# Key scores over the whole 114-row operand stack, and a new order of work at the phase borders, in three small-head attention layers

## The chip, the cores and the metric

One NeuronCore of a Trainium2 chip runs the whole program in one launch. The metric is the device time of an execution in microseconds; the median of three runs of the kernel before is 2126.83 us (2121.86 to 2130.58).

## The reference

Four transformer layers on x of shape (4, 256, 512), float32. Each layer adds an attention of the normalised x and then a feed-forward part of the normalised x:

```
x = x + attn_l(layernorm(x));  x = x + ffn_l(layernorm(x))      # l = 0, 1, 2, 3
```

Layer 0 has 32 heads of 128. The change is in the attention of layers 1 to 3, which have 32 heads of only 16 (8 key/value heads in layers 1 and 2, 16 in layer 3):

```
q, k, v = projections of layernorm(x)        # layers 1, 2: rotary; layer 3: biases, no rotary, no output matrix
scores  = q k^T * scale;  causal mask;  softmax;  out = probs v;  out @ wo
```

Every one of the four batches of 256 tokens goes through all of this.

## The kernel before

`attention(a, sub, m, ...)` is called once each for layers 1, 2 and 3. Each engine's program is written out by hand, in order, and the engines meet in semaphores. Tokens come in two tiles of 128.

**The stack.** Heads of 16 are too small for the precision that the kernel wants in its fast float type (fp32r), so each head's query and key are laid on partitions as a stack of 114 rows: rows 0 to 63 hold mask rows (queries `fm`, keys `gm`: their product is 0 where a key may be seen and hugely negative where not), rows 64 to 111 three copies of 16 rows (high part, high part, low part of q against high, low, high of k), rows 112 and 113 minus the row maximum (high and low part) against ones. `ksT` has 384 key columns: the first 128 keys with the mask, the first 128 keys without, the second 128 keys with the mask. The mask rows are written once per stage; the 48 rows of q and k are scattered for each batch by DMAs from SP's queue (`scatter_q` three each for four groups of heads, `scatter_k` six each), which wait until the batch before has used the rows (`key_scored`).

**A batch b** (`back(b)`) has two phases.

The row phase scores queries against keys to find each row's maximum: 12 units in `ROW_ORDER` (`score`, L1309, contraction over rows 0 to 111, with the mask rows), each reduced by the vector engine (`row_maxima`, L1050, `reduce_max`). Two units alternate between PSUM banks 0-1 and 2-3. "M0" and "M1" flip the maxima (L1317), and `neg_high` (L1193) and `neg_low` (L1054) put them as shift rows into the stack, with a DMA each. Between the units TensorE also does the next batch's work: `norm_tensor` flips x (L183) at the very start, `project` (L1265) one chunk of 128 output columns per unit (5 chunks in layers 1 and 2, 6 in layer 3), `project_values` (L1275), and for the batch before `flip_output` 2 and 3 (L1376), `flip_attn` (L1384) and `output_piece` (L1392).

The key phase computes scores again, keys on partitions, so that exp gives the transposed probabilities directly. Eight units of four heads: `key_score(e)` (L1339, L1344) into banks 0-2 or 5-7, contracting over rows 64 to 113 (`rows = slice(MASK_ROWS, SHIFT + 2)`), `exps` on ScalarE (L1209, 1536 columns), `mask_prob` on GpSimd (L988: two `affine_select` that zero the future), `attend(e)` (L1364: values of 32 columns for four heads side by side in the array), `keep_oT` on the vector engine (L1061). TensorE issues `key_score(e)`, then `attend(e - 2)`. `flip_output` 0 and 1 come at e = 6 and 7, and `divide` (L1069, L1073) normalises. On the vector engine the normalisation of batch b + 2 (`norm_next`) stands at the start of the key phase; its two small steps on GpSimd stand ahead of the masks.

Of the kernel before, what the change touches and what calls it, by code (L numbers as in the profile page):

```python
# [84 lines left out]
def four_layers(nc, dram, out):  # L85
    with ExitStack() as stack:
# [663 lines left out]
        def stage_buffers(tag, kv, spare, spare_end):  # L750
# [20 lines left out]
            m.ones, _ = place(tag + "_ones", [2, SEQ], at=at + (SEQ + BLOCKS) * 4)  # L771
# [21 lines left out]
        def make_masks(pool, m, before):  # L793

# [24 lines left out]
        def spread_masks(sp, m, before):  # L819
# [5 lines left out]
            sp.dma_start(m.ksT[SHIFT:SHIFT + 2, :, P:BLOCKS].bitcast(F32), m.ones[:, :].unsqueeze(1).to_broadcast([2, m.kv, SEQ]))\  # L825
# [25 lines left out]
        prob_masked = sem("prob_masked")  # L851
# [11 lines left out]
        O_BANK, FLIP_BANK = (3, 4, 3, 4, 3, 3, 3, 4), (4, 4, 6, 7)  # L863
# [3 lines left out]
        def attention(a, sub, m, wqkv, wo, weights, early_loads, late_load, normed_before=False, norm_after=False):  # L867
# [27 lines left out]

            SCALAR_CHUNKS = range(0, kc)
# [3 lines left out]
            with nc.Block() as block:  # L900
# [60 lines left out]
                def _(pool):  # L961
# [20 lines left out]
                    def mask_prob(b, e):  # L982
                        pool.wait_ge(exped, (b + t0) * UNITS + e + 1)
                        p = m.probT[:, e % 3, :]
                        first = p[:, 0:4 * SEQ].rearrange("p (h t) -> p h t", h=4)[:, :, 0:P]
                        second = p[:, 4 * SEQ:PROB].rearrange("p (h t) -> p h t", h=4)
                        for part in (first, second):
                            last = nc.gpsimd.affine_select(part, part, pattern=[[0, 4], [1, P]], channel_multiplier=-1, base=0,  # L988
                                                           compare_op=ALU.is_ge, fill=0.0)
                        last.then_inc(prob_masked, 1)  # L990

# [11 lines left out]
                    for b in range(BATCH):  # L1003
                        if b + 1 < BATCH:
                            front(b + 1)
                        if b + 2 < BATCH:
                            norm_gpsimd(pool, sub, b + 2)
                        if b == BATCH - 1 and norm_after:
                            norm_gpsimd(pool, sub + 1, 0)
                        for e in range(UNITS):  # L1010
                            mask_prob(b, e)

                @block.vector
                def _(dve):
# [82 lines left out]
                    def back(b):  # L1097
                        more, before = b + 1 < BATCH, b > 0
                        for pos, u in enumerate(ROW_ORDER):
                            if u == "M0":  # L1100
                                continue
                            if u == "M1":
                                break
                            row_maxima(b, pos)
                            if before and pos in (0, 1):
                                divide(b - 1, 2 + pos)
                            if before and not rotary and pos in (2, 3):
                                add_output(b - 1, pos - 2)
                            if more and pos in (3, 5, 6):
                                mul_rope(b + 1, {3: 0, 5: 1, 6: 2}[pos])  # L1110
# [43 lines left out]
                def _(act):  # L1154
# [23 lines left out]

                    def keep_values(b):
# [32 lines left out]
                    def back(b):  # L1212
                        more, before = b + 1 < BATCH, b > 0
                        if more:
                            norm_scalar(act, sub, b + 1, xT, 5, -1)
# [10 lines left out]
                        for e in range(UNITS):  # L1226
                            exps(b, e)

# [20 lines left out]
                def _(pe):  # L1249
# [70 lines left out]
                    def key_score(b, e):  # L1320
# [15 lines left out]
                        bank, rows = 5 * (e % 2), slice(MASK_ROWS, SHIFT + 2)  # L1336
                        for j in range(2):
                            h = 4 * e + 2 * j
                            nc.tensor.matmul(ps[:, bank + j, :].rearrange("p (h t) -> p h t", h=2), m.ksT[rows, h // rep, P:2 * P],  # L1339
                                             m.qsT[rows, h:h + 2, :], start=True, stop=True)  # L1340
                        for j in range(4 // rep):
                            h = 4 * e + rep * j
                            o = ps[:, bank + 2, j * rep * P:(j + 1) * rep * P].rearrange("p (h t) -> p h t", h=rep)
                            last = nc.tensor.matmul(o, m.ksT[rows, h // rep, 2 * P:3 * P], m.qsT[rows, h:h + rep, P:SEQ], start=True, stop=True)  # L1344
                        last.then_inc(key_scored, 1)

                    def attend(b, e):
# [4 lines left out]
                        elif e in (2, 3, 4):  # L1352
                            pe.wait_ge(oT_ready, turn * UNITS + (e - 1))
                        elif e in (5, 6):
                            pe.wait_ge(oT_ready, turn * UNITS + e)
                        elif e == 7:
                            pe.wait_ge(attn_ready, turn * 4 + 2)
                        pe.wait_ge(prob_masked, turn * UNITS + (e + 1))
                        p = m.probT[:, e % 3, :]
                        for kt in range(QT):  # L1360
                            for j in range(4):
                                pr = p[:, j * SEQ:(j + 1) * SEQ] if kt == 0 else p[:, 4 * SEQ + j * P:4 * SEQ + (j + 1) * P]
# [4 lines left out]
                    def flip_output(b, c):  # L1367
                        turn, half, i = b + t0, c // 2, c % 2
                        if i == 0:
                            pe.wait_ge(oT_ready, turn * UNITS + 4 * (half + 1))  # L1370
                        if c == 1:
# [24 lines left out]

                    def back(b):
                        more, before = b + 1 < BATCH, b > 0
                        turn = b + t0
                        if more:  # L1400
                            if before:
                                pe.wait_ge(exped, turn * UNITS)
                                pe.wait_ge(oT_ready, turn * UNITS)
                            norm_tensor(pe, sub, b + 1, xn, 5, -1)
                        for pos, u in enumerate(ROW_ORDER):
# [4 lines left out]
                            if before and pos == 0:  # L1410
# [1073 lines left out]
```

## Time and profile before

| | us |
|---|---|
| median of 3 runs | 2126.83 |
| the profiled execution | 2127.31 |
| its span | 2125.5 |
| PE (TensorE matmul) busy | 1867.9 (88%) |
| PEld (weight loads) busy | 1505.5 (71%) |
| DVE (VectorE) busy | 1092.5 (51%) |
| ACT (ScalarE) busy | 607.5 (29%) |
| POOL (GpSimd) busy | 579.6 (27%) |

The page's strips cut the span into 40 slices of 53 us and give the busy share of each engine and the clock granted to TensorE in tenths. Full speed is 2.4 GHz; 0.50 in a window is 1.2 GHz. Times in rows are from the start of the span. Layer 1's attention lies at about 830 to 1100, layer 2's at 1190 to 1440, layer 3's at 1740 to 1965. A busy PE isn't one at its peak: at half clock the same matmul is busy about twice as long.

### The profile page before, as it was taken

The numbers are of one execution on the slowest core, as the hardware profiler recorded it, in microseconds if no ns is written. First come the engines' busy times: TensorE is split into PE (matmuls) and PEld (weight loads), VectorE is DVE, ScalarE is ACT, GpSimd is POOL, SyncE is SP. The second block draws the span as 40 slices with busy tenths as digits, with TensorE's granted clock in tenths as the row PEclk, the third lists the DMA queues.
The fourth block names the chain that finished last, engine by engine and source line by source line (L and its number), as shares of the span: only waits on it lengthen the run. The fifth ranks groups of instructions, "written<-read, shape, count | busy, mean of one in ns | idle before, by whom it ended". The sixth has DMA issues, their size and how long they took to land. (4 is left out here: it accounts for less than half of the span.)

```text
span 2125.5 us, 31531 instructions
## 1 busy us (share of the span) xinstructions
PE 1867.9 (88%) x11458; PEld 1505.5 (71%) x11458; DVE 1092.5 (51%) x2470; ACT 607.5 (29%) x1466; POOL 579.6 (27%) x925
## 2 busy tenths in 40 slices
PE   5999999999999976889897698898999848898897
PEld 5888888888888865556554565557888736665786
DVE  5767477567747644455437444437222214444654
ACT  3334244233424321222221132225111113332422
POOL 2333243234424332322121232311111212221121
PEclk9999999999999987688688777778999967775999
DMA  4010101101010034322101522211000283331100
GB/s 160 5 46 1 57 1 45 47 11 46 1 45 1 2 81 126 45 35 40 31 1 49 118 43 43 43 52 44 1 1 1 85 122 54 50 45 15 40 20 21
DMA packets 54764, 88.93 MB, mean 42 GB/s; under 512 B 7652, under 2 KB 45716, under 8 KB 51540
## 3 DMA queue, kind: packets, MB, share of 16 engines
q1 hardware_dynamic: 52180, 71.99, 16.0%
q10 hardware_dynamic: 2432, 14.94, 1.9%
q8 instruction: 92, 1.51, 0.3%
q14 instruction: 60, 0.49, 0.1%
HBM read 49.11 MB, written 2.10 MB: 24 GB/s over the span
## 5 line engine op out<-in xcount | busy, mean ns | idle before, releaser
L1050 DVE TENSOR_REDUCE s_rowmax<-ps 128x8 f32<-128x1024 f32 (+1 forms) x144 | 173.9, 1222 | 178.9 <-PE ps L1309 178.3
L1309 PE MATMUL ps<-s_ksT,s_qsT 112*128 112x128 f32 (+1 forms) x768 | 151.5, 343 | 60.7 <-DMA s_qsT<-s_hl 23.1
L355 POOL TENSOR_TENSOR l_qT<-l_qT,l_t_sin 128x256 f32<-128x256 f32 x128 | 93.4, 730 | 338.8 <-DVE l_t_sin L414 338.8
L1309 PEld LDWEIGHTS ps<-s_ksT,s_qsT 112*128 112x128 f32 x768 | 123.8, 228 | 84.8 <-issue 43.3
L988 POOL TENSOR_SCALAR_AFFINE_SELECT s_probT<-s_probT 128x512 f32<-128x512 f32 x192 | 118.2, 644 | 224.4 <-ACT s_probT L1209 223.8
L1209 ACT ACTIVATE s_probT<-ps 128x1536 f32<-128x1536 f32 x96 | 138.0, 1450 | 133.4 <-PE ps L1344 133.4
L492 ACT ACTIVATE l_probT<-ps 128x384 f32<-128x384 f32 x128 | 63.0, 492 | 339.6 <-PE ps L581 339.6
L200 PE MATMUL ps<-l_xT_hi,l_wq_hi 128*128 128x256 f32 x512 | 153.2, 299 | 0.0
L1364 PE MATMUL ps<-s_probT,s_val 128*32 128x256 f32 (+1 forms) x1536 | 135.2, 505 | 13.7 <-POOL s_probT L988 13.7
L202 PE MATMUL ps<-l_xT_hi,l_wq_lo 128*128 128x256 f32 x512 | 145.0, 283 | 0.0
L201 PE MATMUL ps<-l_xT_lo,l_wq_hi 128*128 128x256 f32 x512 | 145.0, 283 | 0.0
L1061 DVE COPY s_oT<-ps 128x256 f32<-128x256 f32 x96 | 40.8, 425 | 202.7 <-PE ps L1364 202.7
L1265 PE MATMUL ps<-xT,s_wp 128*128 128x256 f32 x512 | 132.7, 411 | 5.7 <-ACT xT L190 5.7
L1364 PEld LDWEIGHTS ps<-s_probT,s_val 128*32 128x32 f32 x1536 | 57.5, 155 | 95.2 <-issue 90.6
L200 PE MATMUL ps<-l_wo_hi,l_oT_hi 128*128 128x512 f32 x256 | 111.6, 436 | 7.3 <-DVE l_oT_lo L196 4.0
L1265 PEld LDWEIGHTS ps<-xT,s_wp 128*128 128x128 f32 x512 | 102.5, 208 | 20.8 <-ACT xT L190 6.7
L1339 PE MATMUL ps<-s_qsT,s_ksT 50*128 50x512 f32 x192 | 107.8, 657 | 6.5 <-DVE x L1082 5.0
L200 PEld LDWEIGHTS ps<-l_xT_hi,l_wq_hi 128*128 128x128 f32 x512 | 98.2, 192 | 11.3
L202 PE MATMUL ps<-l_wo_hi,l_oT_lo 128*128 128x512 f32 x256 | 101.1, 395 | 0.0
L367 POOL TENSOR_TENSOR l_prob<-l_prob,l_rowsum 128x256 f32<-128x256 f32 x128 | 100.3, 784 | 0.0
L200 PE MATMUL ps<-xT_hi,w_hi 128*128 128x256 f32 (+1 forms) x352 | 100.0, 284 | 0.0
L201 PE MATMUL ps<-l_wo_lo,l_oT_hi 128*128 128x512 f32 x256 | 99.6, 389 | 0.0
(304 smaller groups left out, 4750.4 us busy)
## 6 DMA issues: line engine op xcount, KB each, us to landing
s_qsT<-s_hl SPq DMA_DIRECT2D x144, 128.0 KB, 4.3
l_wo<-l_wo_dram SPq DMA_DIRECT2D x9, 1024.0 KB, 8.4
l_wq<-l_wq_dram SPq DMA_DIRECT2D x8, 1024.0 KB, 5.8
s_ksT<-s_hl SPq DMA_DIRECT2D x48, 128.0 KB, 4.2
l_w<-l_w_dram ACTq DMA_DIRECT2D x1, 5504.0 KB, 15.7
s_qsT<-s_fm SPq DMA_DIRECT2D x2, 2048.0 KB
s_ksT<-s_hl SPq DMA_DIRECT2D x48, 64.0 KB, 3.6
l_w<-l_w_dram SPq DMA_DIRECT2D x3, 768.0 KB, 5.9
```

The costliest lines, as they stand in the source:

```text
L200: nc.tensor.matmul(o, lhs[0], rhs[0], start=start, stop=False)
L201: nc.tensor.matmul(o, lhs[0], rhs[1], start=False, stop=False)
L202: return nc.tensor.matmul(o, lhs[1], rhs[0], start=False, stop=stop)
L355: nc.gpsimd.tensor_tensor(dst, dst, t_sin[:, u % 2, :], ALU.add).then_inc(roped, 1)
L367: nc.gpsimd.tensor_tensor(prob[:, s, P:3 * P], prob[:, s, P:3 * P], rowsum[:, s, 1:2].to_broadcast([P, 2 * P]), ALU.mult).then_inc(scaled, 1)
L988: last = nc.gpsimd.affine_select(part, part, pattern=[[0, 4], [1, P]], channel_multiplier=-1, base=0, compare_op=ALU.is_ge, fill=0.0)
L1050: nc.vector.reduce_max(o, s, AX.X).then_inc(maxed, 1)
L1209: nc.scalar.activation(m.probT[:, e % 3, :], ps[:, bank:bank + 3, :].rearrange("p a t -> p (a t)"), ACT.Exp, scale=SCALES[a]).then_inc(exp ...
L1265: last = nc.tensor.matmul(o, m.wp[:, k, n * P:(n + 1) * P], xT[:, k, :], start=(k == 0), stop=(k == KC - 1))
L1309: last = nc.tensor.matmul(o, m.qsT[0:SHIFT, h, i * P:(i + 1) * P], keys, start=True, stop=True)
L1339: nc.tensor.matmul(ps[:, bank + j, :].rearrange("p (h t) -> p h t", h=2), m.ksT[rows, h // rep, P:2 * P], m.qsT[rows, h:h + 2, :], start=T ...
L1364: last = nc.tensor.matmul(o, m.val[:, turn % 2, kt, (4 * e + j) // rep, :], pr, start=(kt == 0), stop=(kt == 1))
```

## The change

- Key scores contract over rows 0 to 113 of the stack (`0:SHIFT + 2`). The first 128 keys are scored against the first 128 queries with the masked key columns, against the second 128 with the unmasked ones, the second 128 keys with masked ones. Each of the three 128-column blocks of `ksT` gets its own bank, and one matmul for each key/value head: three of 512 columns a unit in layers 1 and 2, as before, six of 256 columns in layer 3 in place of two of 512 and two of 256. The rows of ones now cover all 384 key columns.
- `mask_prob` and its semaphore go; `attend` waits for the exp.
- `flip_x` and `keep_x` replace `norm_tensor` and `norm_scalar` from batch 1 on: x of batch b + 2 is flipped inside the key phase of batch b, into banks 3 and 4, after units 5 and 7. Only batch 1 is flipped ahead of the first row phase. Bank numbers and the waits of `attend` and `flip_output` follow from that.
- Projection chunks 0 and 1 of the next batch and `flip_output` 2 and 3 of the last stand ahead of the first row score; the other chunks follow at the positions of `PROJECT_AT`. On the vector engine both second-half `divide`s come ahead of the first maximum, and `mul_rope` at positions 1, 4 and 6 instead of 3, 5 and 6.

```diff
@@ spread_masks
-            sp.dma_start(m.ksT[SHIFT:SHIFT + 2, :, P:BLOCKS].bitcast(F32), m.ones[:, :].unsqueeze(1).to_broadcast([2, m.kv, SEQ]))\
+            sp.dma_start(m.ksT[SHIFT:SHIFT + 2, :, :].bitcast(F32), m.ones[:, :].unsqueeze(1).to_broadcast([2, m.kv, BLOCKS]))\
@@
-        O_BANK, FLIP_BANK = (3, 4, 3, 4, 3, 3, 3, 4), (4, 4, 6, 7)
+        O_BANK, FLIP_BANK, X_BANK = (3, 4, 3, 4, 4, 4, 3, 7), (3, 3, 6, 7), (3, 4)
+            PROJECT_AT = {1: 2, 3: 3, 4: 4, 6: 5} if kc == 2 else {1: 2, 3: 3, 4: 4}
@@ gpsimd
-                    def mask_prob(b, e):
-                        pool.wait_ge(exped, (b + t0) * UNITS + e + 1)
...
-                        for e in range(UNITS):
-                            mask_prob(b, e)
@@ vector, back(b)
+                            if before and pos == 0:
+                                divide(b - 1, 2)
+                                divide(b - 1, 3)
                             row_maxima(b, pos)
-                            if before and pos in (0, 1):
-                                divide(b - 1, 2 + pos)
-                            if more and pos in (3, 5, 6):
-                                mul_rope(b + 1, {3: 0, 5: 1, 6: 2}[pos])
+                            if more and pos in (1, 4, 6):
+                                mul_rope(b + 1, {1: 0, 4: 1, 6: 2}[pos])
@@ scalar, back(b)
-                        if more:
-                            norm_scalar(act, sub, b + 1, xT, 5, -1)
+                        if b == 0:
+                            keep_x(1, 0)
+                            keep_x(1, 1)
...
                         for e in range(UNITS):
                             exps(b, e)
+                            if flip_next and e == 5:
+                                keep_x(b + 2, 0)
+                        if flip_next:
+                            keep_x(b + 2, 1)
@@ tensor, key_score
-                        bank, rows = 5 * (e % 2), slice(MASK_ROWS, SHIFT + 2)
-                        for j in range(2):
-                            h = 4 * e + 2 * j
-                            nc.tensor.matmul(ps[:, bank + j, :]..., m.ksT[rows, h // rep, P:2 * P], m.qsT[rows, h:h + 2, :], ...)
-                        for j in range(4 // rep):
-                            ...
-                            last = nc.tensor.matmul(o, m.ksT[rows, h // rep, 2 * P:3 * P], m.qsT[rows, h:h + rep, P:SEQ], ...)
+                        bank = 5 * (e % 2)
+                        for c, queries in enumerate((slice(0, P), slice(P, SEQ), slice(P, SEQ))):
+                            for j in range(4 // rep):
+                                h = 4 * e + rep * j
+                                o = ps[:, bank + c, j * rep * P:(j + 1) * rep * P].rearrange("p (h t) -> p h t", h=rep)
+                                last = nc.tensor.matmul(o, m.ksT[0:SHIFT + 2, h // rep, c * P:(c + 1) * P],
+                                                        m.qsT[0:SHIFT + 2, h:h + rep, queries], start=True, stop=True)
@@ tensor, attend
-                        elif e == 7:
+                        elif e == 6:
                             pe.wait_ge(attn_ready, turn * 4 + 2)
-                        pe.wait_ge(prob_masked, turn * UNITS + (e + 1))
+                        pe.wait_ge(exped, turn * UNITS + (e + 1))
@@ tensor, flip_output
+                        if c == 0 and b + 2 < BATCH:
+                            pe.wait_ge(xT_ready, (sub * BATCH + b + 2) * QT + 1)
@@ tensor
+                    def flip_x(b, i):
+                        number = (sub * BATCH + b) * QT + i
+                        pe.wait_ge(normed, number + 1)
+                        if b >= 2:
+                            pe.wait_ge(oT_ready, (b - 2 + t0) * UNITS + (3, 6)[i])
+                        for k in range(KC):
+                            last = nc.tensor.transpose(ps[:, X_BANK[i], k * P:(k + 1) * P], xn[:, i, k * P:(k + 1) * P], ident[:, :])
+                        last.then_inc(flipped, 1)
@@ tensor, back(b)
-                            norm_tensor(pe, sub, b + 1, xn, 5, -1)
+                        if b == 0:
+                            flip_x(1, 0)
+                            flip_x(1, 1)
+                        if more:
+                            project(b + 1, 0)
+                        if before:
+                            flip_output(b - 1, 2)
+                            flip_output(b - 1, 3)
+                        if more:
+                            project(b + 1, 1)
                         for pos, u in enumerate(ROW_ORDER):
...
-                            if before and pos == 0:
-                                flip_output(b - 1, 2)
-                                flip_output(b - 1, 3)
-                            if more and 1 <= pos <= m.chunks:
-                                project(b + 1, pos - 1)
+                            if more and pos in PROJECT_AT:
+                                project(b + 1, PROJECT_AT[pos])
...
                             if e >= 2:
                                 attend(b, e - 2)
+                            if flip_next and e == 5:
+                                flip_x(b + 2, 0)
                             if e >= 6:
                                 flip_output(b, e - 6)
+                            if flip_next and e == 7:
+                                flip_x(b + 2, 1)
```

## Rows read from the trace of the kernel before

**Rows 1.** The page: busy line, two strips, and the mask's group.

```profile
PE 1867.9 (88%) x11458; PEld 1505.5 (71%) x11458; DVE 1092.5 (51%) x2470; ACT 607.5 (29%) x1466; POOL 579.6 (27%) x925
...
PEclk9999999999999987688688777778999967775999
...
L988 POOL TENSOR_SCALAR_AFFINE_SELECT s_probT<-s_probT 128x512 f32<-128x512 f32 x192 | 118.2, 644 | 224.4 <-ACT s_probT L1209 223.8
```

**Rows 2.** Windows over two row phases: busy us per engine, clock, DMA.

```profile
912.20:941.10 28.90, 27.69 (x157) 21.74 (x157) 21.93 (x27) 3.40 (x7) 6.52 (x6) 1.00 0.06 8
1251.00:1283.20 32.20, 30.94 (x157) 24.51 (x157) 22.03 (x27) 3.40 (x7) 6.51 (x6) 0.89 0.05 6
```

**Rows 3.** Windows inside 12 key phases (the third, their sum), then the whole phases' sum.

```profile
...
1005.00:1020.00 15.00, 15.00 (x95) 7.42 (x87) 2.81 (x7) 6.61 (x5) 6.88 (x12) 0.50 0.40 70
...
sum 167.00, PE 167.00 PEld 87.19 DVE 30.04 ACT 72.48 POOL 69.77; mean PE 13.92 PEld 7.27 DVE 2.50 ACT 6.04 POOL 5.81
...
sum 314.60, PE 294.35 PEld 158.95 DVE 81.38 ACT 142.47 POOL 130.06; mean PE 24.53 PEld 13.25 DVE 6.78 ACT 11.87 POOL 10.84
```

**Rows 4.** Timeline, one unit in the third key phase of layer 1.

```profile
1008.79 1.23 POOL L988 TENSOR_SCALAR_AFFINE_SELECT s_probT<-s_probT 128x512 f32<-128x512 f32 x2 [1.69 <-ACT s_probT L1209]
...
1011.61 1.22 PE L1339 MATMUL ps<-s_qsT,s_ksT 50*128 50x512 f32 x2
...
1013.19 1.51 PE L1364 MATMUL ps<-s_probT,s_val 128*32 128x256 f32 x16
...
1013.29 1.45 ACT L1209 ACTIVATE s_probT<-ps 128x1536 f32<-128x1536 f32 x1 [1.56 <-PE ps L1344]
```

**Rows 5.** Windows at the ends of the second and the last key phase.

```profile
966.25:969.00 2.75, 2.75 (x33) 1.37 (x32) 1.11 (x3) 0.00 (x0) 0.35 (x1) 0.50 0.78 140
969.50:970.50 1.00, 0.89 (x8) 0.86 (x8) 0.01 (x1) 0.22 (x1) 0.00 (x0) 0.97 1.16 106
...
1959.25:1962.50 3.25, 3.25 (x36) 1.83 (x32) 1.10 (x3) 1.07 (x1) 1.22 (x2) 0.50 0.02 5
1962.75:1963.50 0.75, 0.75 (x17) 0.24 (x8) 0.43 (x1) 0.00 (x0) 0.00 (x0) 0.94 0.00 0
```

**Rows 6.** Timeline, starts of key phases (the third, then the second).

```profile
1001.26 1.45 ACT L1209 ACTIVATE s_probT<-ps 128x1536 f32<-128x1536 f32 x1 [0.52 <-PE ps L1344]
...
1002.05 0.69 PE L1339 MATMUL ps<-s_qsT,s_ksT 50*128 50x512 f32 x2 [0.83 <-DVE x L1082]
...
1003.01 2.79 ACT L1209 ACTIVATE s_probT<-ps 128x1536 f32<-128x1536 f32 x2 [0.30 <-PE ps L1344]
...
947.64 1.51 PE L1364 MATMUL ps<-s_probT,s_val 128*32 128x256 f32 x16 [3.12 <-POOL s_probT L988]
```

**Rows 7.** Timeline, SP's last key scatter and the next row score.

```profile
1024.23 0.61 SPq L930 DMA_DIRECT2D s_ksT<-s_hl  x1
...
1028.72 1.94 PE L1309 MATMUL ps<-s_ksT,s_qsT 112*128 112x128 f32 x8 [3.79 <-DMA s_ksT<-s_hl]
```

**Rows 8.** Timeline: a projection chunk and transposes, at the full and low clock.

```profile
863.12 1.89 PE L1265 MATMUL ps<-xT,s_wp 128*128 128x256 f32 x8
...
913.11 1.06 PE L1376 MATMUL ps<-ident,s_oT 128*128 128x128 f32 x8
...
857.00 3.60 PE L1265 MATMUL ps<-xT,s_wp 128*128 128x256 f32 x8
...
1017.64 1.12 PE L1376 MATMUL ps<-ident,s_oT 128*128 128x128 f32 x4
```

**Rows 9.** Sums of windows, key start to next row score (six, three), last phases.

```profile
sum 176.40, PE 149.11 PEld 76.72 DVE 45.34 ACT 75.58 POOL 65.92; mean PE 24.85 PEld 12.79 DVE 7.56 ACT 12.60 POOL 10.99
...
sum 82.80, PE 78.52 PEld 48.26 DVE 20.96 ACT 36.01 POOL 32.96; mean PE 26.17 PEld 16.09 DVE 6.99 ACT 12.00 POOL 10.99
...
sum 77.20, PE 72.86 PEld 39.19 DVE 18.47 ACT 35.62 POOL 31.18; mean PE 24.29 PEld 13.06 DVE 6.16 ACT 11.87 POOL 10.39
```

**Rows 10.** Timeline, ahead of the first row scores of layer 1.

```profile
852.04 1.94 PE L1309 MATMUL ps<-s_ksT,s_qsT 112*128 112x128 f32 x8 [3.15 <-DMA s_qsT<-s_hl]
```

More of the change, by code:

```diff
@@ L770, in stage_buffers @@
             m.gm, _ = place(tag + "_gm", [MASK_ROWS, BLOCKS], at=at + SEQ * 4)
-            m.ones, _ = place(tag + "_ones", [2, SEQ], at=at + (SEQ + BLOCKS) * 4)
+            m.ones, _ = place(tag + "_ones", [2, BLOCKS], at=at + (SEQ + BLOCKS) * 4)
             m.rb, _ = place(tag + "_rb", [P, QT, 2, HD * 8], at=at + PROB * 4)
@@ L850, in four_layers @@
         exped = sem("exped")
-        prob_masked = sem("prob_masked")
         attended = sem("attended")
@@ L980, in front @@
                             keep_low(b, u)
-                    def mask_prob(b, e):
-                        pool.wait_ge(exped, (b + t0) * UNITS + e + 1)
[L984 to L990, printed above, removed]
                     if not normed_before:
@@ L1177, in keep_high, with keep_x @@
                             last.then_inc(hi_ready, 1)
+                    def keep_x(b, i):
+                        act.wait_ge(flipped, (sub * BATCH + b) * QT + (i + 1))
+                        nc.scalar.activation(xT[:, :, i * P:(i + 1) * P], ps[:, X_BANK[i], :].rearrange("p (k t) -> p k t", k=KC),
+                                             ACT.Copy).then_inc(xT_ready, 1)
                     def keep_values(b):
@@ L1212, in back @@
                     def back(b):
-                        more, before = b + 1 < BATCH, b > 0
-                        if more:
-                            norm_scalar(act, sub, b + 1, xT, 5, -1)
+                        more, before, flip_next = b + 1 < BATCH, b > 0, b + 2 < BATCH
+                        if b == 0:
+                            keep_x(1, 0)
+                            keep_x(1, 1)
                         if before and rotary:
@@ L1395, in output_piece @@
                             last.then_inc(out_done, 1)
+                    def flip_x(b, i):
[6 more added lines that the diff above has]
+                        last.then_inc(flipped, 1)
                     def back(b):
-                        more, before = b + 1 < BATCH, b > 0
+                        more, before, flip_next = b + 1 < BATCH, b > 0, b + 2 < BATCH
                         turn = b + t0
+                        if b == 0:
+                            flip_x(1, 0)
+                            flip_x(1, 1)
                         if more:
-                            if before:
-                                pe.wait_ge(exped, turn * UNITS)
-                                pe.wait_ge(oT_ready, turn * UNITS)
-                            norm_tensor(pe, sub, b + 1, xn, 5, -1)
+                            project(b + 1, 0)
[4 more added lines that the diff above has]
+                            project(b + 1, 1)
                         for pos, u in enumerate(ROW_ORDER):
@@ L1409, in back @@
                                 score(b, pos)
-                            if before and pos == 0:
-                                flip_output(b - 1, 2)
-                                flip_output(b - 1, 3)
-                            if before and rotary and pos == 2:
+                            if before and rotary and pos == 1:
                                 flip_attn(b - 1)
-                            if more and 1 <= pos <= m.chunks:
-                                project(b + 1, pos - 1)
-                            if more and pos == m.chunks + 1:
+                            if more and pos in PROJECT_AT:
+                                project(b + 1, PROJECT_AT[pos])
+                            if more and pos == (6 if kc == 1 else 8):
                                 project_values(b + 1)
```

15 lines of the change are left out of this document (4 added, 11 removed).

## The prediction

> **What bounds the kernel now.** I read the busy line and the two strips of the page first: TensorE (PE) is busy 88% of the span, and its granted clock, 1.00 through the first third, falls under 0.9 in three places, which are the attention stages of layers 1 to 3, the only ones that the diff touches [rows 1]. Then I cut the stages into windows. Each runs four batches, a row phase (row scores, maxima, the next batch's projections) and a key phase (eight units of key scores, exp, mask, attend). A row phase is PE at 1.00 with 27.69 of 28.90 us busy, and VectorE (DVE) 21.93 [rows 2]. A key phase is PE at 0.50, that is at 1.2 GHz, without one idle moment: 12 stretches, one from inside each key phase, hold 167.00 us, PE busy 167.00, ScalarE (ACT) 72.48, GpSimd (POOL) 69.77 [rows 3]. The 12 key phases are 314.60 us, 15% of the span [rows 3]. In steady state a unit takes 3.01 us (ACT's exp of 1.45 and its wait of 1.56 for PE): key scores 1.58 (1011.61 to 1013.19), attend the other 1.43; the mask that the attend at 1013.19 needs had ended at 1010.02, 3.2 us before [rows 4]. So the half clock of PE is the bound there, not the mask.
>
> **Why the clock is low.** It isn't idleness: PE is full. In every key phase it comes back at the same place, the end, where attends run with no key scores between them: 966.25 to 969.00 is two attends at 0.50, 969.50 shows 0.97; in the last one 1959.25 to 1962.50 is at 0.50, 1962.75 at 0.94 [rows 5]. These are the second and the last of 12 key phases; the other ten do the same. In the middle, where half of the work is the same attends and the other half key scores, it never rises in 167 us. Attends use all 128 rows (four 32-column outputs side by side); the key scores are 50*128, partitions 64 to 113 only [rows 4]. Row scores, 112*128, and projections, 128*128, run at 1.00. What tells them apart is how much of the array the key scores fill. I read the trace so: half-filled key scores hold the clock down, 114-row ones won't.
>
> The page "TensorE: Matmul & The Clock Gate" of the Trainium skill (Part 1 and "Why this matters for your kernels") lets the clock follow how busy the engine was and asks only that there be no idle gaps; nothing there depends on rows. This trace does not agree: busy 15.00 of 15.00 us at 0.50 [rows 3]. By the page the change would leave the clock as it is (rival A's time); by the rows it lifts it.
>
> **The change part by part.** The sum is against the profiled run, 2127.3 us (span 2125.5); the median shown, 2126.8, is the same within 0.5.
>
> *Key scores over 114 rows.* Three 512-column matmuls per unit stay three in layers 1 and 2 (the same 1536 columns). Layer 3 goes from four to six of 256 columns; the two more weight loads I put at 0.1 us a unit at most (a load and a 128-column matmul of a row score are 1.94/8 = 0.24 us at the low clock [rows 7], 0.12 at the full one; two more loads of which half hides). At full clock a unit is half: 3.01/2 = 1.51. It can't go under ACT: two exps back to back take 2.79, 1.40 each [rows 6]. Bounds of a unit: 1.40 and 3.01; I take 1.51, as the clock argument is a direct comparison of like rows.
>
> *Mask gone.* 192 selects, 118.2 us of POOL [rows 1]. In steady state hidden. At the start of a phase it is not always: with the norm ahead of it on POOL, attend 0 came after 3.12 us idle for POOL at 947.64 [rows 6]. The exp alone will release it.
>
> *One key phase then*, start S at the first key score. Exp 0 ends at S+2.4 (1001.26+1.45-1000.26 [rows 6]); units 2 to 5 with attends 0 to 3 need 4 x 1.51: S+8.5. Four transposes of x (two of four batches) 0.41 (eight are 0.82, below): 8.9. Key 6 and attend 4, output flip 0, key 7 (0.78): last key score ends at 11.6 (11.2 without x), against 22.1 to 22.7 and 20.0 now. Attend 5, flip 1 and x flip 1: 13.1. Attend 6 now waits for the second divide, some 1.0 us after flip 1 (what is queued behind it is attend 7 alone; exp 7 has ended by 13.1): 14.2, attend 7 14.9 (14.5 without x). ACT gets two copies of 0.60 inside the phase: exp 7 ends near 13.1, still ahead of attend 7.
>
> *Where the gain is cut.* SP sends the six key scatters only after the last key score (1020.3), the sixth at 1024.23, and it has landed when the row scores start, 1028.72, after 3.79 us of idle PE: 8.4 us from the last key score [rows 7]. That does not shrink. So in layers 1 and 2 start to next row score goes from 176.4 us over six [rows 9] to 6 x (11.4+8.4) = 118.8: **-57.6**. PE has by then 14.9 plus 3.9 (next point) = 18.8, under 19.8, so it is covered, and uncovered only if the scatter gets faster. In layer 3 the first half of the keys can be sent after unit 4, and PE sets the end: 82.8 us over three [rows 9] to 14.9+3.9+0.8 twice and 14.5+0.8+0.8 once, 55.3: **-27.5**. The three last batches, 77.2 [rows 9] to 3 x 14.5+0.8: **-32.9**.
>
> *Projections and output flips ahead of the row scores.* A projection chunk is 1.54 us from start to start (1.89 less the overlap of 0.35 with what follows), eight output transposes 0.82 (1.06 less 0.24) [rows 8]. Two chunks and the flips, 3.9 us, leave the row phase and go in the scatter's shadow: four row phases of layers 1 and 2, and two last ones with flips only: -(4 x 3.9+2 x 0.8) = **-17.2**. DVE, 21.93 less the two divides, still fits in 25.0. Layer 3: -(2 x 3.9+0.8) = **-8.6**, already paid for in the 55.3. Batch 0: PE idles 3.15 us for the scatter before the first score and more ahead of it [rows 10]; the chunks may run at the low clock (3.16 each: 3.60 less the overlap [rows 8]) and DVE bounds the rest: between 0 and -3.9 each; I take -2: **-6**. Bound of the whole point: 0 and -36.
>
> *Row phases at the low clock.* Two of layer 2 take 32.20 against 28.90, at 0.89 against 1.00 [rows 2]; with the 4 us hole filled they should stay up: **-6.6** (0 to -6.6).
>
> *What it costs.* The starts of key phases keep holes (0.83 us for the residual add at 1002.05 [rows 6]), and the clock may fall there before attends begin. I charge 1.2 us in each of 12: **+14** (0 to +36, three us each, if the phase starts low and has to climb). The longer row of ones and the clear are set-up, once per stage, beside the projections of batch 0: 0.
>
> Sum: -57.6-27.5-32.9-17.2-8.6-6-6.6+14 = -142.4; 2127.3-142.4 = **1985 us**. Own range: without the +14 and with the ACT pace (0.11 x 84 units, 9) 1962; with key starts at +36 and nothing from moved work (32) 2039.
>
> **Rivals.**
> A. The clock stays low in key phases (it follows busyness, or attends of 32 columns count little, or full rows aren't enough). For: nothing in the trace has 114 rows and 512 columns between attends. Against: 12 rises of 12 after attends alone, no rise with 50-row scores. Moved work gives -32; the x flips cost 6 x 2.1 (0.26 us each at this clock) less the 6 x 1.1 they leave, +6; the mask stall at phase starts (3.1 us at most, six phases, 1.2 the nearest other) -4. 2127-30 = 2097.
> B. The clock swings: falls in each phase's start and at the flips and waits, and is high for half of the phase. Half of the key gain of 118: 2127-59-20 = about 2048.
> C. Slower: the clock stays low, and past the end of the key phase too. Then flips of x, attends 5 to 7, output flips and two chunks at 3.16 stand before the first row score: 1.4+1.0+1.0+2.9+3.2+1.9+3.2 = 14.6 us (1.04 for four transposes at this clock, twice that less the overlap for eight, 3.16 for a chunk [rows 8]) against 7.6 from the last key score now (904.6 to 912.2), +7.0 in nine transitions, and DVE, which has nothing to reduce until then, takes the row phase over (21.9+2 of 28.9), so only part of the 3.9 comes back: +5 x 9 = +45, 2172. It decides where low-clock work ahead of the scores is longer than the 8.4 us of scatter. Against: the last attends lift the clock today before that work begins.
>
> **How the numbers follow.** Forecast 0.79, A 0.10, B 0.07, C 0.04. Ten out of a hundred at 2097 and four above are left out, and some under the low end: range 1950 to 2060, which takes in B. The low end adds 12 us to the own range for row phases that begin warm in batch 3. A change under 0.5% (10.6 us) could not be told from none. Faster: forecast, B and nearly all of A, 0.93; within 0.5%: A where the moved work brings nothing, 0.03; slower: 0.04.
>
> **What would show it.** PE's clock 0.9 or more from S+4 to the end of key phases; a unit of 1.5 us; ACT busy some 90% there with no 1.56 us waits; row scores starting 8 us after the last key score, on the DMA; no GpSimd between exp and attend; row phases of batch 1 and 2 near 25 us. The step that decides is the clock: units at 3.01 and 0.50 make it wrong at once. If it is high and the time is above 2040, what I missed are waits in the phase (the copy of x on ACT, the divide before attend 6) or row phases that DVE bounds.

## The result and the profile after

The changed kernel takes 1976.91 us (median of 4, 1975.35 to 1985.88) against 2126.72; the ratio is 0.9305, 95% interval 0.9276 to 0.9334. The profiled execution is the slowest of the four, 1985.88 us with a span of 1983.6. The prediction was 1985 (1950 to 2060). The profiled spans differ by 141.9 us, and the sum of the prediction was 142.4.

The page after, its busy line, the strip of TensorE's granted clock and the group of the new key scores:

```profile
PE 1754.6 (88%) x11522; PEld 1455.0 (73%) x11522; DVE 1089.3 (55%) x2470; ACT 606.2 (31%) x1466; POOL 460.7 (23%) x733
...
PEclk9999999999999998789999789888999977986999
...
L1342 PE MATMUL ps<-s_qsT,s_ksT 114*128 114x512 f32 (+1 forms) x384 | 102.2, 403 | 8.1 <-DVE x L1072 6.2
```

PE is busy for the same 88% of a shorter span. What changed beside [rows 1] is the clock: the troughs of the three attention stages are shallower.

The same windows as in [rows 3], on the changed kernel: a whole key phase for the first batch of layer 1, the third, the second of layer 3, and the sum over all 12 (window, then busy us of PE, PEld, DVE, ACT, POOL, clock, DMA share, GB/s).

```profile
871.80:890.50 18.70, 18.26 (x171) 10.62 (x169) 7.38 (x18) 12.99 (x11) 1.73 (x4) 0.82 0.45 87
...
965.10:981.30 16.20, 14.29 (x162) 8.12 (x160) 5.44 (x13) 11.77 (x9) 0.00 (x0) 1.00 0.75 91
...
1714.60:1733.30 18.70, 18.26 (x195) 13.40 (x193) 7.38 (x18) 12.99 (x11) 1.72 (x4) 0.82 0.61 89
...
sum 209.60, PE 195.51 PEld 123.81 DVE 78.90 ACT 148.47 POOL 12.08; mean PE 16.29 PEld 10.32 DVE 6.57 ACT 12.37 POOL 1.01
```

The 12 key phases fell from 314.60 to 209.60 us. In layers 1 and 2 batches 1 to 3 run at 1.00 from end to end. In layer 3 and in the first batches of layers 1 and 2 each is low in its first microseconds and climbs. The timeline of one unit, to be set beside [rows 4]:

```profile
971.20 0.96 PE L1342 MATMUL ps<-s_qsT,s_ksT 114*128 114x512 f32 x3
972.09 0.86 PE L1361 MATMUL ps<-s_probT,s_val 128*32 128x256 f32 x16
972.88 0.96 PE L1342 MATMUL ps<-s_qsT,s_ksT 114*128 114x512 f32 x3
...
975.56 1.45 ACT L1205 ACTIVATE s_probT<-ps 128x1536 f32<-128x1536 f32 x1 [0.23 <-PE ps L1342]
```

A unit is 1.68 us (971.20 to 972.88), scores 0.89 and attend 0.79; the exp waits 0.23 us for PE where it waited 1.56. PE is still the bound.

The row phases of batches 1 and 2 of layers 1 and 2, beside [rows 2], and the last batch's of layer 1:

```profile
895.30:919.80 24.50, 23.47 (x133) 17.89 (x133) 20.58 (x23) 3.40 (x7) 6.53 (x6) 1.00 0.03 4
...
1187.70:1212.10 24.40, 23.39 (x133) 17.78 (x133) 20.57 (x23) 3.40 (x7) 6.51 (x6) 1.00 0.05 7
...
987.60:1012.90 25.30, 22.86 (x93) 16.51 (x93) 15.33 (x14) 1.57 (x3) 0.00 (x0) 0.72 0.02 3
```

The 32.20 at 0.89 of layer 2 is gone, and 28.90 became 24.50. The last batch, with less to do, takes longer (25.30 at 0.72): it starts behind a hole, as it did before (27.30 at 0.71). In the timeline there the row score at 987.61 has waited 4.68 us of idle PE for the key scatter, ten us after the last key score (beside [rows 7]):

```profile
987.61 2.80 PE L1310 MATMUL ps<-s_ksT,s_qsT 112*128 112x128 f32 x12 [4.68 <-DMA s_ksT<-s_hl]
```

### The profile page after: what moved, and what is told of

Its sections match the earlier page's. It is cut to its first block and busy times, and to the rows that moved or that the text cites. A ratio compares the mean times of both kernels' runs of the same rounds, so it can differ in the third digit from the quotient of the medians.

```text
span 1983.6 us, 31479 instructions
## 1 busy us (share of the span) xinstructions
PE 1754.6 (88%) x11522; PEld 1455.0 (73%) x11522; DVE 1089.3 (55%) x2470; ACT 606.2 (31%) x1466; POOL 460.7 (23%) x733
## 3 DMA queue, kind: packets, MB, share of 16 engines
q8 instruction: 92, 1.51, 0.3%
## 5 line engine op out<-in xcount | busy, mean ns | idle before, releaser
L1310 PE MATMUL ps<-s_ksT,s_qsT 112*128 112x128 f32 (+1 forms) x768 | 140.9, 333 | 39.7 <-DVE s_rowmax L1040 14.9
L1310 PEld LDWEIGHTS ps<-s_ksT,s_qsT 112*128 112x128 f32 x768 | 117.7, 223 | 64.9 <-DVE s_rowmax L1040 25.4
L1266 PE MATMUL ps<-xT,s_wp 128*128 128x256 f32 x512 | 137.8, 423 | 7.6 <-ACT xT L190 5.6
L1342 PE MATMUL ps<-s_qsT,s_ksT 114*128 114x512 f32 (+1 forms) x384 | 102.2, 403 | 8.1 <-DVE x L1072 6.2
L201 PE MATMUL ps<-xT_lo,w_hi 128*128 128x256 f32 (+1 forms) x352 | 99.7, 283 | 0.0
L202 PE MATMUL ps<-xT_hi,w_lo 128*128 128x256 f32 (+1 forms) x352 | 99.4, 282 | 0.0
L201 PEld LDWEIGHTS ps<-l_xT_lo,l_wq_hi 128*128 128x128 f32 x512 | 98.0, 191 | 0.0
```

The lines of the kernel that those rows point to most:

```text
L201: nc.tensor.matmul(o, lhs[0], rhs[1], start=False, stop=False)
L202: return nc.tensor.matmul(o, lhs[1], rhs[0], start=False, stop=stop)
L1266: last = nc.tensor.matmul(o, m.wp[:, k, n * P:(n + 1) * P], xT[:, k, :], start=(k == 0), stop=(k == KC - 1))
L1310: last = nc.tensor.matmul(o, m.qsT[0:SHIFT, h, i * P:(i + 1) * P], keys, start=True, stop=True)
L1342: last = nc.tensor.matmul(o, m.ksT[0:SHIFT + 2, h // rep, c * P:(c + 1) * P], m.qsT[0:SHIFT + 2, h:h + rep, queries], start=True, stop=True)
```

## The experiments

All ratios are against the kernel before on the same chip. The runs were on three chips (experiments 1 to 4, 5 to 8, 9 to 11), on which the kernel before takes 2129.4, 2132.1 and 2126.0 us, so kernels of different groups are compared by their ratios. `A` is the changed kernel, `B` the one before. The kernels of experiments 1, 2, 4 and 10 leave the mask (in 2 also the product of queries and keys) out of the probabilities; they serve for their times alone.

**1 to 3. How much of the array the key scores fill.** A with another slice of partitions in the key scores, nothing else.

```diff
-  m.ksT[0:SHIFT + 2, ...], m.qsT[0:SHIFT + 2, ...]
+  m.ksT[MASK_ROWS:SHIFT + 2, ...], m.qsT[MASK_ROWS:SHIFT + 2, ...]   # first: 50 rows
+  m.ksT[0:MASK_ROWS, ...], m.qsT[0:MASK_ROWS, ...]                   # second: 64 rows
+  m.ksT[0:96, ...], m.qsT[0:96, ...]                                 # third: 96 rows
```

50 rows. Expected: 

> The changed kernel with key scores contracting over partitions 64 to 113 again (the mask rows are left out of the key phase, so the probabilities see the future); order of work, banks and the missing GpSimd pass are the changed kernel's. Theory (the full-row key scores lift the clock): key phases fall back to 0.50 to 0.58, a unit to 3.0 us, and of the 150 us gained only the moved work is left: about 2095 us. Rival (the gain is the missing GpSimd pass and the order of work; the clock follows from fewer waits): the clock stays at 1.00 in key phases and the time at about 1977 us.

Measured: 2077.3 us, ratio 0.9782 (0.9739 to 0.9825), 18 us under what I expected. 11 of 12 key phases are back at 0.50 to 0.60. The order of work and the missing mask alone are worth 2%; the rows are what turns that into 7%. The windows of that kernel: a whole key phase, a stretch from its middle, and then the one that surprised me.

```profile
932.10:957.60 25.50, 24.67 (x170) 13.09 (x169) 7.89 (x19) 13.07 (x11) 1.72 (x4) 0.60 0.40 73
940.00:950.00 10.00, 10.00 (x65) 4.99 (x63) 1.27 (x3) 4.95 (x4) 0.00 (x0) 0.50 0.38 64
1354.70:1370.90 16.20, 14.56 (x161) 8.07 (x160) 5.44 (x13) 11.77 (x9) 0.00 (x0) 1.00 0.02 4
```

The last batch of layer 2 ran at 1.00 from end to end, with 50-row key scores, in exactly the 16.20 us of 114 rows. In five others of that profile the clock was still high at the first key score and fell 3 to 5 us later, each time behind the 0.83 us in which TensorE waits for the residual add; never in the middle, where it is fully busy. So half-filled scores do not in themselves pull a high clock down. This could not be seen in the trace of before, where the clock was high at the first key score of six phases and fell in all six. With 114 rows the same wait (1.03 us) never cost the clock: in layers 1 and 2 none of six such phases fell in A's profile, and none of six in experiment 7. TensorE's timelines of batch 1 of layer 1, with 50 rows and then A:

```profile
933.88 1.67 PE L1342 MATMUL ps<-s_qsT,s_ksT 50*128 50x512 f32 x6 [0.83 <-DVE x L1072]
935.48 0.86 PE L1361 MATMUL ps<-s_probT,s_val 128*32 128x256 f32 x16
936.34 1.50 PE L1342 MATMUL ps<-s_qsT,s_ksT 50*128 50x512 f32 x3
937.77 1.51 PE L1361 MATMUL ps<-s_probT,s_val 128*32 128x256 f32 x16
```

```profile
921.72 1.63 PE L1342 MATMUL ps<-s_qsT,s_ksT 114*128 114x512 f32 x6 [1.03 <-DVE x L1072]
923.28 0.86 PE L1361 MATMUL ps<-s_probT,s_val 128*32 128x256 f32 x16
924.20 0.96 PE L1342 MATMUL ps<-s_qsT,s_ksT 114*128 114x512 f32 x3
925.09 0.86 PE L1361 MATMUL ps<-s_probT,s_val 128*32 128x256 f32 x16
```

64 rows. Expected: 

> The changed kernel with key scores over partitions 0 to 63, the mask rows alone (no product of queries and keys, no shift). Still half of the array's partitions, but 64 filled rows instead of 50. Theory as I hold it: half an array, clock stays low, about 2095 us. If the number of rows counts finely and the 50-row kernel was just below the mark, it could rise: then about 1980. Rival (order of work and GpSimd): 1977.

Measured: 2048.8 us in one run. Windows over three key phases of layer 1 (batches 1, 2 and 3):

```profile
931.90:948.80 16.90, 15.86 (x170) 9.02 (x170) 7.88 (x19) 12.89 (x11) 1.73 (x4) 1.00 0.63 96
977.60:1003.40 25.80, 24.16 (x161) 11.92 (x160) 5.44 (x13) 11.88 (x9) 0.00 (x0) 0.56 0.35 73
1026.80:1043.00 16.20, 14.55 (x161) 8.05 (x160) 7.88 (x19) 11.77 (x9) 1.72 (x4) 1.00 0.01 3
```

Three of 12 ran at 1.00 from end to end, the two here and one of layer 2; a fourth was mixed, 23.2 us at 0.65; the others lay between 0.50 and 0.57 (the expectation of experiment 10 counts four at 1.00; it is three). Neither of my readings had that.

96 rows. Expected: 

> The changed kernel with key scores over partitions 0 to 95: mask rows and two of the three copies, without the third copy and without the shift. Three quarters of the array. Theory: attends (full) and key scores at three quarters together fill more than the stretches of attends and transposes after which the clock rose before, so it is high: 1.00 in key phases and about 1977 us. If only a full array lifts it: about 2095.

Measured: 1986.8 us in one run, the time of A within 0.5%. Three quarters of the array are enough to lift it: every key phase is at 0.75 or more. But it isn't 1.00 throughout as I expected: in two of the six phases that began high it fell behind the wait at the start and climbed again (both 0.90). So the rows count twice: in batches 1 to 3 of layers 1 and 2 the start cost the clock in five of six phases with 50 rows, three of six with 64, two of six with 96 (one profile each), none of twelve with 114 (two profiles); and once it is low, it climbs with 96 and 114 rows, in one phase with 64, and in none with 50.

**4. The mask alone.** B without `mask_prob`; attend waits for `exped`.

```diff
...
-                        for e in range(UNITS):
-                            mask_prob(b, e)
...
-                        pe.wait_ge(prob_masked, turn * UNITS + (e + 1))
+                        pe.wait_ge(exped, turn * UNITS + (e + 1))
```

Expected: 

> The kernel before with the GpSimd mask left out (attend waits for the exp; the probabilities see the future), everything else as before. Theory: PE bounds the key phase at 0.50, so only the stalls at phase starts go (3.1 us in about four phases, 1.2 in four others): 2126 less 5 to 15, about 2117 us. Rival (the mask was the bound): more than 50 us faster, clock up.

Measured: 2112.8 us, ratio 0.9926 (0.9896 to 0.9956), 16 us. In the profiled run, 2104.5 us, one key phase, the last of layer 1, ran at 1.00 in 15.6 us, some 9 us less than its neighbours: that is a good part of it, and more evidence for what the first experiment showed. The mask was no bound.

**5 and 6. The rows alone, then the rows and no mask,** both in B's order of work. With the rows come the changed kernel's three key blocks, and the order of the probabilities that goes with them; experiment 1 is the one that changes the rows and nothing else.

```diff
-                        bank, rows = 5 * (e % 2), slice(MASK_ROWS, SHIFT + 2)
...
+                        bank = 5 * (e % 2)
+                        for c, queries in enumerate((slice(0, P), slice(P, SEQ), slice(P, SEQ))):
...
+                                last = nc.tensor.matmul(o, m.ksT[0:SHIFT + 2, h // rep, c * P:(c + 1) * P], ...)
```

Expected of the first: 

> The kernel before with nothing changed but the key scores: 114 rows, three blocks in three banks. The GpSimd mask stays between exp and attend, and so does the old order of work. Theory: this alone lifts the clock in key phases; the mask (1.23 us after each exp) then comes late for attend 0 to 7 by up to 0.7 us a unit, so a unit is 1.8 to 2.3 us: key phases 18 to 20 us in place of 26.2, about 2040 us (2020 to 2060). Rival (the mask and order make the gain): above 2110.

Expected of the second: 

> As the run before, and the GpSimd mask gone too (the masked key columns do it): the changed kernel without its new order of work. Theory: unit 1.69 us as in the changed kernel, key phases 17.5 us; the moved projections and flips are missing: about 2010 us (2000 to 2025). Rival (order of work brings nothing): 1977.

Measured: 2062.1 us, 0.9682 (0.9659 to 0.9706), and 2040.5 us, 0.9580 (0.9546 to 0.9615). The first is 2 us above the range that I gave, and for another reason: a unit in the middle is 1.69 us with the mask too, so the mask doesn't come late there. What it costs stands at the phase's start, in the timeline of the first of the two (TensorE):

```profile
1054.94 1.51 PE L1362 MATMUL ps<-s_probT,s_val 128*32 128x256 f32 x16 [3.17 <-POOL s_probT L988]
1056.38 1.65 PE L1341 MATMUL ps<-s_qsT,s_ksT 114*128 114x512 f32 x3
...
1060.98 0.88 PE L1362 MATMUL ps<-s_probT,s_val 128*32 128x256 f32 x16
1061.79 0.98 PE L1341 MATMUL ps<-s_qsT,s_ksT 114*128 114x512 f32 x3
```

3.17 us of waiting, then scores of 1.65 us and attends of 1.51 (low clock), and after some six microseconds of them 0.98 and 0.86. With 114 rows the clock falls behind a wait of 3 us, but it climbs again inside the phase; with 50 it never did.

The second is 30 us above what I expected, and 56 above A (experiment 7, same chip). So the new order is worth more than the 38 us that I had put it at (32 for the work it moves, 6.6 for the clock). The timeline of that kernel at a row phase's start and the window over the phase say why:

```profile
957.95 1.94 PE L1297 MATMUL ps<-s_ksT,s_qsT 112*128 112x128 f32 x8 [4.12 <-DMA s_ksT<-s_hl]
```

```profile
958.00:991.30 33.30, 32.08 (x157) 25.82 (x157) 22.03 (x27) 3.40 (x7) 6.50 (x6) 0.86 0.02 3
```

It was 28.90 at 1.00 in B [rows 2]. From the last key score to the next row score it is 7.6 us in B and 8.8 here: the scatter behind it takes its 8 to 9 us as ever, but the attends and flips that PE has beside it, over 6 us of work in B with the clock low for most of it, are done in about 4 at the full clock. PE idles 4.12 us, and the row phase behind starts at the low clock. Layer 1's two such row phases grow from 28.9 to 33.4 and 33.3, layer 2's, low in part before, from 32.2 to 33.1 and 33.3. B's old order gives part of the gain back.

**7. A again,** beside its variants. Expected: 

> The changed kernel itself, on the same chip as its variants: 1977 us by both theories.

Measured: 1984.35 us, 0.9306 (0.9283 to 0.9329).

**8 and 9. Idle time filled with matmuls that nobody reads,** in A.

```diff
+                    def fill(bank, n, width):
+                        for k in range(n):
+                            nc.tensor.matmul(ps[:, bank, 0:width], ident[:, :], wqkv[:, k % KC, 0:width], start=True, stop=True)
...
+                        if before and not more and rotary:
+                            fill(5, 5, 512)                       # ahead of the last batch's row scores
...
+                            if not rotary and pos >= 9 and pos <= 12:
+                                fill(7, 1, 256)                   # late in layer 3's row phases
...
+                            if e == 0:                            # second kernel only
+                                pe.wait_ge(val_ready, turn + (2 if more else 1))
+                                fill(4, 1, 512)
```

Expected of the first: 

> The changed kernel with idle TensorE time filled by matmuls whose results nobody reads: five of 128 rows and 512 columns ahead of the last batch's row scores in layers 1 and 2 (4.7 us of idle there), and one of 256 columns after each of the row scores at positions 9 to 12 in layer 3. Theory (low clock after idle stretches is what is left): the last row phases of layers 1 and 2 go from 25.3 and 26.5 us at 0.72 and 0.64 to 21 to 22, the starts of layer 3's key phases from 0.8 to 1.0 and 3 us shorter each: 1955 to 1965 us. Rival (those phases are bound by VectorE, the filler only stands in the way): 1977 to 1990.

Measured: 1969.76 us, 0.9246 (0.9225 to 0.9267); A beside it 1984.35. It is the fastest kernel of this study, 14.6 us under A, though 5 short of my range. Windows: two key phases of layer 3, 16.40 at 1.00, where A has 19.8 and 18.7 at 0.76 and 0.82. The last row phase of layer 1 is 23.30 at 0.85, not the 21 to 22 I gave: the fill covers most of the hole, not all. Layer 3's last row phase got longer, 23.70 against 21.90: there the filler stands in the way.

```profile
989.10:1012.40 23.30, 20.65 (x95) 13.79 (x93) 15.15 (x14) 1.46 (x3) 0.00 (x0) 0.85 0.03 4
1659.30:1675.70 16.40, 15.39 (x195) 11.17 (x193) 7.29 (x18) 12.89 (x11) 1.73 (x4) 1.00 0.86 100
1702.80:1719.20 16.40, 15.39 (x195) 11.17 (x193) 7.29 (x18) 12.89 (x11) 1.73 (x4) 1.00 0.84 102
```

Expected of the second: 

> The filled kernel (five wide matmuls ahead of the last batch's row scores in layers 1 and 2, one narrow one at four late positions of layer 3's row phases) with one more in each key phase: a 128-row, 512-column matmul after the first key scores, where TensorE otherwise waits for the residual add and the first exp. Theory (what costs at a key phase's start is the fall of the clock there): only the first batches still start low, 2 or 3 us each: 1962 to 1968 against 1969.8 of the filled kernel. Rival (starts are no longer lost, the matmul only delays the second key scores): 1969 to 1980.

Measured: 1974.12 us, 0.9284 (0.9262 to 0.9307). No gain (the two intervals just overlap, the second kernel on the slow side): in the profile the key phases are 199.9 us against 199.2 of the first. In A's shape no start is lost in batches 1 to 3 of layers 1 and 2, so there was nothing to win; the rival was right.

**10. 50 rows, filled.** The second filled kernel with `MASK_ROWS:SHIFT + 2` in the key scores. Expected: 

> The same filled kernel with key scores over 50 rows again (mask rows left out of the key phase). In the 50-row run one key phase of twelve ran at 1.00 from end to end and in the 64-row run four did. Theory as it now stands (half-filled key scores don't pull a high clock down in steady state; they let it fall at the sparse start, and then never let it rise): with starts filled, 8 or more of 12 key phases at 1.00, 1975 to 2010 us. Rival (half-filled key scores pull it down wherever they are; the one high phase was chance): at most two high phases, 2055 to 2080 us.

Measured: 2014.3 us, 0.9469 (0.9440 to 0.9498), 4 us over my range. Eight of 12 key phases are at 1.00. Windows: batches 1 and 0 of layer 1, then batches 3 and 2 of layer 3.

```profile
933.50:950.50 17.00, 16.76 (x172) 9.37 (x171) 7.89 (x19) 12.89 (x11) 1.73 (x4) 1.00 0.63 95
876.10:904.60 28.50, 28.48 (x172) 14.79 (x171) 7.38 (x18) 13.07 (x11) 1.73 (x4) 0.53 0.31 62
...
1833.70:1850.10 16.40, 15.55 (x187) 10.54 (x186) 4.75 (x12) 11.78 (x9) 0.00 (x0) 1.00 0.02 4
1780.00:1808.70 28.70, 27.86 (x187) 17.57 (x186) 4.75 (x12) 11.88 (x9) 0.00 (x0) 0.50 0.64 87
```

TensorE's instructions are the same within each pair, 17.0 us or 28.5, 16.4 or 28.7. It refines the theory: with half-filled scores a key phase keeps the clock that it has once its sparse start is over; with 96 or 114 rows a low one climbs. What it enters with isn't enough: of the four low phases the two of layer 3 were at 1.00 until the first key score, and the clock fell 0.1 and 1.2 us behind it. In batches 1 to 3 of layers 1 and 2, where experiment 1 kept the clock in one phase of six, the fill kept it in all six. And the rows are still worth something with every start filled: 0.9469 against 0.9284 of experiment 9, 2%.

**11. The old order, hole filled.** The kernel of experiment 6 with four wide matmuls (five for the last batch) ahead of the first row score of layers 1 and 2.

```diff
+                        if before and rotary:
+                            fill(6, 4 if more else 5, 512)
```

Expected: 

> The kernel before with 114-row key scores, without the GpSimd mask, in the old order of work (2040.5 us), and four wide matmuls of no use (five for the last batch) put where TensorE waits for the scatter ahead of the first row score in layers 1 and 2. Theory (most of what the new order brings is that it keeps the clock up over the 4 us hole, seen as 33.3 us row phases at 0.86 that fall at their start): row phases of batches 1 and 2 go to 29 us at 1.00, last ones from 27 to 24: 2040 less 17 and less 6, about 2017 us. Rival (the new order pays only through the work it moves): 2040 to 2046.

Measured: 2016.64 us, 0.9485 (0.9462 to 0.9509). Its timeline and the row phase's window (the profile shows each of the four float32 matmuls as two):

```profile
948.96 3.60 PE L1385 MATMUL ps<-l_qkv,ident 128*128 128x512 f32 x8
953.13 1.08 PE L1297 MATMUL ps<-s_ksT,s_qsT 112*128 112x128 f32 x8 [0.57 <-DMA s_ksT<-s_hl]
```

```profile
953.10:981.80 28.70, 27.45 (x156) 21.73 (x157) 21.93 (x27) 3.40 (x7) 6.51 (x6) 1.00 0.03 4
```

Work without use made the kernel faster: by 24 us as measured, by 1% or 20 us by the ratios, since experiment 6 ran on a chip where B takes 6 us more. The windows agree: the four row phases of batches 1 and 2 went from 133.2 to 114.8 us, the two last ones from 54.5 to 50.9 (layer 1's fell to 22.9, layer 2's, at 28.0, gained nothing). So of the 56 us of the new order (58 by the ratios) some 20 to 24 is the clock kept over the hole, and what is left, 32 to 38, goes to the work moved, for which I had 32. No run separates that rest further.

## Why the prediction was right, and where it was not

The mechanism held: the rows lifted the clock. That the total came out within 8 us of the median, and the profiled difference within 1 us of the sum, was luck: two groups of terms were wrong by some 17 us each and cancelled. Profiled windows, us:

| | predicted | measured |
|---|---|---|
| key start to next row score, layers 1, 2, six [rows 9] | -57.6 | 176.4 to 131.3: -45.1 |
| the same, layer 3, three [rows 9] | -27.5 | 82.8 to 67.2: -15.6 |
| last key phases, three [rows 9] | -32.9 | 77.2 to 50.8: -26.4 |
| starts of key phases | +14 | in the three rows above |
| row phases, batches 1, 2 of layers 1, 2 | -15.6-6.6 | 122.2 to 97.8: -24.4 |
| row phases, last batches of layers 1, 2 | -1.6 | 54.6 to 51.9: -2.7 |
| row phases, batches 1 to 3 of layer 3 | -8.6 | 82.0 to 68.2: -13.8 |
| row phases, first batches | -6 | 92.0 to 77.3: -14.7 |
| sum | -142.4 | -142.7 |

Key phases: -104 predicted, -87.1 measured. The term that was mis-sized is the unit, 1.51 us, for which I halved the 3.01; it is 1.68, with 50 rows at 1.00 as with 114. Scores measured 0.89 where half is 0.79, attend 0.79 where half is 0.72. The traces show the excess spread over the matmuls, but not its cause: the second and third score matmul start 0.43 us apart at the low clock (experiment 1) and 0.24 at the full one. The flat 1.2 us for starts was right as a sum and wrong in its place: next to nothing in batches 1 to 3 of layers 1 and 2, which stay at 1.00, 2.3 to 3.4 us in each of layer 3 (against experiment 8, where they run at 1.00), and 2.0 and 0.4 in the first batches of layers 1 and 2, which enter low after the sparse end of the row phase. In phases at 1.00 the last key score comes 12.5 to 12.9 us after the start (11.2 to 11.6 predicted). The wait of attend 6 for the divide is there, 0.81 us, and the scatter's 8.4 us too: 7.9 to 8.5 where projections cover it, but 10.0 and 9.4 ahead of the last batch. There the sixth scatter took 5.5 and 6.2 us from its issue to the row score, against 4.5 in [rows 7], and in layer 1 one of the six issues took SP 1.93 us in place of 0.60; why it landed later, no run shows.

Row phases: -38.4 predicted, -55.6 measured. The moved work was sized well for batches 1 and 2 of layers 1 and 2 (24.5 us against the 25.0 that I gave). It was undervalued elsewhere: first batches and layer 3 gained 14.7 and 13.8 where I gave 6 and 8.6. Both come with the new order, as experiment 6, in the old one, has none of it (first batches 30.2, 29.4 and 32.3 us, layer 3's 29.0, 29.0 and 23.8). In the first batches little of it is the clock, which rose in layer 1 (0.78 to 0.85) and stayed in layers 2 and 3 (0.79, and 0.82 to 0.81); in layer 3's batches 1 and 2 it rose from 0.93 to 1.00 and 0.96. That the order of work is also what keeps the clock up over a hole, which the shorter key phase itself makes longer, was in the prediction only as the 6.6 us of layer 2; experiment 6 shows that without it the row phases of layer 1 would have grown by 4.4 us each and those of layer 2 by 1.

The argument from the rows was right in what it forecast and too strong as worded. "Half-filled key scores hold the clock down" is true of a clock that is low already, and half-filled scores lose a high one at a short wait that 114 rows get over; they don't pull it down where PE is fully busy (experiments 1 and 10). The "12 rises of 12 after attends alone" were 11: in the third key phase of layer 3 the clock rose 0.7 us behind the last attend, among the row scores. Rival A had 2097 us; with the rows taken back the kernel takes 2077, and what rival A describes, a clock that rows don't move, is refuted by experiment 1 against A, where the rows alone differ. Rival B, the swing, happened at the starts in layer 3 (0.76 to 0.82) and in the first batches of layers 1 and 2 (0.82, 0.92). For rival C there is no trace: no row phase of batches 1 and 2 is below 0.96. The page "TensorE: Matmul & The Clock Gate" of the Trainium skill (Part 1 and "Why this matters for your kernels") has the clock follow how busy the engine was, and advises against idle gaps. The rule fails in the middle of a key phase (busy 10.00 of 10.00 at 0.50 in experiment 1); the advice holds at the phase borders, where filling a gap of 4.12 us kept the next row phase at 1.00 (experiment 11).

What stays open: what lies between 64 rows (three of 12 phases at 1.00) and 96 (all at 0.75 or more), each looked at in one run. Nor do the runs tell apart the number of rows, which blocks of partitions they lie in and what they hold (the rows added are mask rows): no two kernels had the same number of rows with another place or other values. I did not try to send the key scatter over two queues to shorten the last batch's hole.

## What to carry to other kernels

Where TensorE is fully busy at half clock, look at how many rows its matmuls fill. Rows that the array would leave empty cost no time (16.20 us for a key phase of 50 rows and of 114, both at 1.00), and here carrying the mask on them replaced a pass of another engine and let the clock climb. When a phase gets shorter, look at what behind it doesn't: a DMA of unchanged length became a 4 us hole, and the hole cost the clock of the following phase. Put real work there, or useless work if there is none.

## What the runs showed of the hardware that I had not expected

A key phase of 50-row scores has two steady courses, with the same TensorE instructions in the same order: 17.0 us at 1.00 or 28.5 us at 0.53 (experiment 10). Which it takes is set by the time its first few microseconds are over. How many rows the scores fill also decides whether the clock gets over a wait of about 1 us at the phase's start: lost in five of six phases with 50 rows, in none with 114. Four matmuls that nobody reads, 3.6 us of work, shortened the row phase behind them from 33.3 to 28.7 us.
